# Attention scores in pairs of chunks: two chunks, then two transposing groups, and one maximum over both banks of a pair

## What was changed

The scores of chunks 0 and 1 are computed back to back, then groups 0 and 1 are turned; then chunks 2 and 3, then groups 2 and 3. One maximum reads both banks of a pair, so the chunks of a pair get one width. VectorE's order becomes: maximum, low part 0, low part 1, maximum, low part 2, low part 3. The final maximum over the partial ones still reads four values.

```diff
-CHUNKS = [(c * CH, min(CH, L + 1 - c * CH), min(CH, L - c * CH)) for c in range(4)]
+CHUNKS = [(0, 402, 402), (402, 402, 402), (804, 400, 398), (1202, 400, 399)]
+MAX_KEYS = (402, 399)
...
                     for c in range(4):
-                        if at.has(0):
+                        if at.has(0) and c % 2 == 0:
                             scores(at, t, c)
+                            scores(at, t, c + 1)
...
-                    for c, (_, _, width) in enumerate(CHUNKS):
-                        if at.has(0):
-                            dve.wait_ge(scores_ready, n * 16 + (4 * t + c + 1))
-                            nc.vector.tensor_reduce(mx[:, c:c + 1], score_bank[:, c, 0:width], AX.X, ALU.max).then_inc(max_part, 1)
+                    for c in range(4):
+                        if at.has(0) and c % 2 == 0:
+                            dve.wait_ge(scores_ready, n * 16 + (4 * t + c + 2))
+                            nc.vector.tensor_reduce(mx[:, c:c + 2], score_bank[:, c:c + 2, 0:MAX_KEYS[c // 2]], AX.X, ALU.max).then_inc(max_part, 1)
...
                     if at.has(0):
-                        dve.wait_ge(max_part, n * 16 + (4 * t + 4))
+                        dve.wait_ge(max_part, n * 8 + (2 * t + 2))
```

## The program it belongs to

```python
q_r = jnp.einsum('bshq,hqr->bhsr', q_big, W_qr)
k_r = jnp.einsum('bld,hdr->bhlr', kv_r, W_kr)
scores = jnp.einsum('bhsr,bhlr->bhsl', q_r, k_r)      # 512 x 1601 per head
attn = jax.nn.softmax(scores, axis=-1)
ctx_c = jnp.einsum('bhsl,bld->bhsd', attn, kv_r)
```

## Baseline

| what | before |
|---|---|
| time, median of 3 (lowest to highest) | 2880.53 us (2880.49 to 2881.32) |
| the profiled execution's own span | 2876.9 us |
| PE busy | 2734.5 us (95%), 16308 instructions |
| PEld busy | 2344.0 us (81%) |
| DVE busy | 2094.3 us (73%), 4258 instructions |
| ACT busy | 1702.7 us (59%) |
| POOL busy | 812.1 us (28%) |
| maxima, L837 DVE | 1024, 578.5 us, mean 566 ns |
| low parts, L726 DVE | 1024, 596.0 us, mean 583 ns |

### Profiler output for the unedited kernel

How to read it: one execution, slowest core, us unless ns; L and a number is a source line. 1 busy time by engine, 2 the same in 40 slices (tenths; PEclk the granted TensorE clock), 3 DMA queues, 4 the chain that set the end, 5 groups by cost and what they waited for, 6 DMA issues and landing times. The chain is left out here.

```text
span 2876.9 us, 50846 instructions
## 1 busy us (share of the span) xinstructions
PE 2734.5 (95%) x16308; PEld 2344.0 (81%) x16308; DVE 2094.3 (73%) x4258; ACT 1702.7 (59%) x4063; POOL 812.1 (28%) x632
## 2 busy tenths in 40 slices
PE   5999999988999999979999999799999997999997
PEld 4888888877888888858888888588888886788886
DVE  6777777776777777767777777677777776767765
ACT  4666666655666666646666666466666666434443
POOL 2333333322333333123333332233333330111111
PEclk9999999999999999989999999899999999999999
DMA  3111111020000000110100001100000005001000
GB/s 103 39 39 38 38 38 35 26 72 30 27 26 26 26 26 22 44 42 27 32 26 26 26 26 46 39 28 26 26 26 26 26 13 202 20 28 33 29 26 26
DMA packets 58217, 106.08 MB, mean 37 GB/s; under 512 B 6404, under 2 KB 29192, under 8 KB 56456
## 3 DMA queue, kind: packets, MB, share of 16 engines
q1 hardware_dynamic: 54984, 92.26, 10.0%
q0 software_dynamic: 2560, 8.39, 0.9%
q10 hardware_dynamic: 576, 4.19, 0.4%
HBM read 89.09 MB, written 15.73 MB: 36 GB/s over the span
## 5 line engine op out<-in xcount | busy, mean ns | idle before, releaser
L594 ACT ACTIVATE eT_hi<-turn_bank 128x512 fp32r<-128x512 f32 (+1 forms) x1024 | 528.9, 518 | 393.2 <-PE turn_bank L444 373.3
L726 DVE TENSOR_TENSOR eT_lo<-turn_bank,eT_hi 128x512 fp32r<-128x512 f32 (+1 forms) x1024 | 596.0, 583 | 76.4 <-ACT eT_hi L594 76.4
L658 ACT ACTIVATE e<-score_bank,nmax 128x402 f32<-128x402 f32 (+1 forms) x1024 | 595.1, 598 | 91.3 <-DVE nmax L844 84.3
L837 DVE TENSOR_REDUCE mx<-score_bank 128x1 f32<-128x402 f32 (+1 forms) x1024 | 578.5, 566 | 57.6 <-PE score_bank L391 57.6
L444 PE MATMUL turn_bank<-ident,e 128*128 128x128 f32 (+1 forms) x3328 | 547.8, 278 | 15.6 <-DVE eT_lo L726 12.3
L444 PEld LDWEIGHTS turn_bank<-ident,e 128*128 128x128 f32 (+1 forms) x3328 | 395.3, 140 | 147.0 <-issue 67.6
L389 PE MATMUL score_bank<-kvT_hi,qc_hi 128*128 128x402 f32 (+1 forms) x1024 | 420.3, 410 | 8.3 <-DVE qc_lo L726 5.2
L391 PE MATMUL score_bank<-kvT_hi,qc_lo 128*128 128x402 f32 (+1 forms) x1024 | 354.0, 346 | 0.0
L390 PE MATMUL score_bank<-kvT_lo,qc_hi 128*128 128x402 f32 (+1 forms) x1024 | 353.4, 345 | 0.0
L336 POOL TENSOR_TENSOR wo_lo<-wo_in,wo_hi 128x512 fp32r<-128x512 f32 x64 | 83.9, 1311 | 809.2 <-ACT wo_hi L594 809.2
L336 POOL TENSOR_TENSOR qr_lo<-straight,qr_hi 128x512 fp32r<-128x512 f32 x188 | 240.6, 1294 | 249.3 <-ACT qr_hi L594 249.3
(11 more groups left out here) (165 smaller groups left out, 5026.9 us busy)
## 6 DMA issues: line engine op xcount, KB each, us to landing
wq_in<-in_w_first SPq DMA_DIRECT2D x64, 256.0 KB, 2.6
wr_in<-in_w_first SPq DMA_DIRECT2D x64, 192.0 KB, 2.4
wo_in<-wo_scratch SPq DMA_DIRECT2D x48, 256.0 KB, 2.7
wr_in<-g_scratch SPq DMA_DIRECT2D x48, 192.0 KB, 2.4
early_ew<-in_expert_w SPq DMA_DIRECT2D x8, 1024.0 KB, 16.1
fold_in<-in_w_fold SPq DMA_DIRECT2D x16, 320.0 KB, 3.1
x_next<-in_x SPq DMA_DIRECT2D x4, 1024.0 KB, 6.1
wo_scratch<-wo_in SPq DMA_DIRECT2D x16, 256.0 KB, 2.1
```

The costliest lines, as they stand in the source:

```text
L594: return nc.scalar.activation(out, in_, ACT.Copy)
L658: nc.scalar.activation(e32[t % 2][:, lo:lo + width], score_bank[:, c, 0:width], ACT.Exp, bias=nmax[:, at.p, t:t + 1], accum_out=sums[:, at ...
L726: return nc.vector.tensor_tensor(out, full, f32(high), ALU.subtract)
L837: nc.vector.tensor_reduce(mx[:, c:c + 1], score_bank[:, c, 0:width], AX.X, ALU.max).then_inc(max_part, 1)
```

## Timing with the edit

The kernel now needs 2.0% more time.

The kernel takes 2938.45 us (2936.53 to 2940.25), 57.5 us more than the kernel before (2880.93 us, now the median of four); the ratio is 1.0201, with a 95% interval of 1.0186 to 1.0215, wholly above 1. The profiled execution spans 2936.8 us, 59.9 us more than before. That is slower, as forecast, but outside the range.

The account below looks back on a forecast made before the run. The prediction took TensorE, busy in 95% of the span, as the bound. A loss of 0.3 to 0.6 us a head, 19 to 38 us over 64 heads, taken as 28 us, gave 2908 us, range 2884 to 2928 us.

Parts of the forecast that it names:

- a head loses 0.3 to 0.6 us, 28 us in all: TensorE's waits for low parts 1 and 2 cost 0.3 to 0.6 us a head, 19 to 38 us over 64 heads.
- The projection slips by about 0.45 us a head: In stage 2 the output projection, already waiting for low part 2 before the change, comes about 0.45 us later.
- Low part 2 begins 3.37 us behind the start of turning: On VectorE the pair's maximum starts at 2.47 us and takes about 0.9 us; low part 2 follows at about 3.37 us.
- The wait for low part 1 costs a stage 0 to 0.1 us: On TensorE group 3 needs low part 1 and can start at about 3.75 us instead of 3.66 us.
- Two things on TensorE wait for the low parts: Group 3 waits for low part 1 in each stage, the output projection for low part 2 in stage 2.
- VectorE isn't the bound: Joining the maxima saves VectorE some 0.1 us a stage, but TensorE bounds the kernel.
- The way to the other side: Fewer matmul-transpose changes on TensorE, banks free sooner: 256 stages return some 51 us, about 2858 us; chance of faster 0.15.

## Afterwards

### Why the direction was right and the size wrong

**The main cause.** The change starts a stage's turning one chunk later, 1.09 us instead of 0.54 us into the stage. The chain that fills and empties the first turning bank twice (TensorE turns a group of tiles into it, ScalarE copies the high part out, VectorE subtracts for the low part, and again for group 2) kept its length, 3.40 us from the start of turning to low part 2 where it was 3.44 us, so the bank came free 0.5 us later. In stage 2 the output projection writes that bank, behind the four groups and, in all but the last head of a batch, one product of the next head. TensorE waited for it: the stage lasted 8.31 us instead of 7.81 us in the median. Over the 60 heads in which the projection runs there that is 30.7 us, of the 59.9 us by which the two profiled spans differ. With stage 2 alone put back in the old order these heads lost nothing, and the kernel took 2902.7 us, against 2938.5 us with the change and 2880.9 us before.

**The step that failed: a head loses 0.3 to 0.6 us, 28 us in all.** The prediction's own terms were a slip of 0.45 us of the projection and up to 0.1 us in each of four stages for the wait of the last group (group 3) on low part 1, which frees the second bank. In stage 2 the small wait comes first and the projection's wait swallows it, so the terms make 0.45 to 0.75 us a head, or 29 to 48 us for 64 heads; the sum counted the small term about once and then went below the large one. Measured were 0.50 + 0.04 + 0.06 + 0.07 = 0.67 us a head in batches 2 to 4. In the traces, heads 1 to 15 of the four batches lost 44.6 us, the fold product's wait included. That alone would have made about 2925 us. The other 15.3 us of the spans' difference, for which the prediction had no term, lie in the first heads (7.3 us), at the seams (6.5 us) and at the start (1.5 us).

**The projection slips by about 0.45 us a head.** Right: its weight load came 0.51 us later (5.29 us into the stage, before 4.78 us).

**Low part 2 begins 3.37 us behind the start of turning, once VectorE has done the joined maximum.** The number held, 3.40 us, but by luck: the path was another. The end of low part 0 frees the bank, TensorE turns group 2 into it 0.15 us later, ScalarE copies it out, and low part 2 starts 0.03 us behind that copy. With the joined maxima cut to 32 columns a bank VectorE stood idle for 0.71 us ahead of low part 2, and it still started 3.40 us behind the start of turning. The two paths end within 0.1 us of one another, so the sum over the wrong one came out nearly right.

**The wait for low part 1 costs a stage 0 to 0.1 us.** Right in size: the stretch from a stage's first matmul to the next product after the four groups went from 3.72 us to 3.78 us in stage 2 (1516.90 to 1520.62 before, 1524.02 to 1527.80 after), and stages 0, 1 and 3 grew by 0.04, 0.06 and 0.07 us. In the trace after, group 3 starts 0.06 us behind the end of low part 1 in the median of every stage; no run tried it.

**Two things on TensorE wait for the low parts.** Two more were missed. In the first batch a fold product writes the same bank in stage 1, behind the four groups; that stage grew from 11.13 to 11.66 us, 7.0 us in the trace. With this stage put back beside stage 2 the kernel took 2897.7 us, 5.0 us less than with stage 2 alone. And in the last head of each batch the projection of stage 3 has no product of a next head ahead of it, so it waits there as well, 1.30 us instead of 0.85 us, 1.8 us in all.

**VectorE isn't the bound.** Right. The maxima fell from 578.5 to 504.1 us and the kernel got slower. With the joined maxima cut to 32 columns a bank VectorE was busy for 1704 us instead of 2082 us, the kernel still took 2929.5 us, and stage 2 still 8.31 us. With four single maxima in the new order it took 2935.7 us. The Trainium skill (Perfetto Trace Analysis, Optimizing Scalar/DVE Operations) says that grouping into larger operations "can improve throughput if the engine is saturated"; this case agrees from the other side, with VectorE at 73% of the span and TensorE at 95% before the change.

**The way to the other side**, 0.1 us saved twice a stage by fewer changes between score matmuls and transposes. It didn't come: two chunks and two groups took 1.89 us before (1516.90 to 1518.79) and 1.88 us after (1524.02 to 1525.90).

**What stays open.** With stage 2 and the first batch's stage 1 both put back, the kernel is 16 us slower than before. In that run's trace stages 0, 1 and 3 account for 10.6 us over all heads, stage 2 of first heads for 2.2 us, the start for 1.9 us, and the seams and the end for 2.0 us, of which the projection's longer waits in stage 3 of the last heads are 1.8 us. In the first heads the granted clock plays in, as the last section shows; why it fell once more there was not tried. Of the change's own 6.5 us at the seams 4.4 us lie at the second one, where TensorE once waited 5.0 us for normalised inputs (no wait there was over 2.9 us before); with four single maxima in the same order of TensorE that seam cost 0.2 us, so the order alone doesn't bring it.

### What to carry to other kernels

When the order on the bound engine is changed, write down for every shared buffer who needs it next, in every stage and every special case, and count from the stage's start to when it comes free; a chain that keeps its length but starts later hands the whole delay to whoever waits at its end. Making an engine cheaper that isn't the bound bought little here: 377 us less of VectorE's work bought 8.9 us of time, and 0.5 us in all but the first heads, the seams and the start. Grouping like work on the bound engine has a price where a stage's producer chain starts later for it. Add up the terms as they were found: a cost a stage counts once for each stage, unless a longer wait behind it swallows it. When a sum meets the measured number, ask of the trace whether the wait ended by the path that was summed.

### What the runs showed of the hardware

Two maxima in one instruction over two banks took 0.985 us, against 2 x 0.566 us in two: 0.15 us less by the mean durations. Two in a row overlap, though: they took 1.04 us from the start of the first to the end of the second (four single maxima in the new order), and in busy time the joined ones saved VectorE 27.6 us against that kernel (2081.6 us, not 2109.2 us), 0.11 us a stage.

A score matmul behind transposes had its successor 0.27 us later (1525.90 to 1526.17 after), one behind other score matmuls 0.18 us. Grouping leaves fewer such places, and yet two chunks and two groups took as long as before: eight transposes in a row ran 0.79 us from their start to the next score matmul (1525.11 to 1525.90), two separate groups of four 0.36 us each by the same measure (1517.44 to 1517.80). So the transposes behind transposes gave back what the matmuls won.

At the seam of two batches TensorE has long gaps, and the granted clock falls. Before the change, after a gap of 2.9 us that ended at 1232.6 us, it was 0.65 from 1230 to 1240 us and 0.50 from 1250 to 1260 us; from 1270 us on it was 1.00 again, and stayed there through a gap of 2.0 us just ahead of stage 2 of the new batch's first head. After the change it also came back to 1.00 (1300 to 1306 us), but then fell once more: to 0.50 from 1311 to 1314 us, behind a gap of 2.0 us at the same place. The seam ahead of it shows the same: 1.00 from 690 to 696 us, 0.50 from 700 to 705 us. The first score matmuls of stage 2 in the second batch's first head, before and after, from the timelines:

```profile
682.25 0.35 PE L389 MATMUL score_bank<-kvT_hi,qc_hi 128*128 128x402 f32 x1
682.43 0.35 PE L390 MATMUL score_bank<-kvT_lo,qc_hi 128*128 128x402 f32 x1
```
```profile
701.65 0.54 PE L392 MATMUL score_bank<-kvT_hi,qc_hi 128*128 128x402 f32 x1
701.98 0.54 PE L393 MATMUL score_bank<-kvT_lo,qc_hi 128*128 128x402 f32 x1
```

They follow one another after 0.18 us before and 0.33 us after, at the 2.4 GHz level (granted clock 1.00 from 682 to 685 us) and at the 1.2 GHz level (0.50 from 701 to 705 us). Stage 2 of the first heads took 1.8 to 1.9 us longer in three batches, at a granted clock of 0.75 to 0.76 over the stage where it was 1.00 before; no sum over steady heads shows that. It goes with the clock and not with that stage's order: with stage 2 in the old order it took 1.6 to 2.0 us longer in the same three batches, at 0.74 to 0.78, and with the new order and single maxima it took no longer in the first batch, at 1.00.
